# The first transfers of a recommender tower in another order, and its wrapped rows stored from the gathered tile

## The edit

The copy of the wrapped rows from DRAM to DRAM, which units 3 to 31 used, is gone, with its semaphores: all units now store their wrapped rows from the gathered tile, in three more transfers behind the store of the rows, as units 0 to 2 already did. The replicated rows of unit 0 are loaded right behind its pairs, ahead of the store of unit 1. The load of unit 1's hidden rows and the store of unit 3's rows stand ahead of the load of unit 1's replicated rows. The eight loads of the tower's weights move from ahead of the loop to the end of its turn 1.

```diff
--- before.py
+++ after.py
@@ -24,8 +24,7 @@
 HOP = 20
 ROWS = FIELDS + HOP + CYC - 1
 STORED = FB * FG
-DIRECT_UNITS = 3
-FIRST_WRAPS = [(STORED, 0, 1, S, P), (STORED + FB - 1, 1, 5, 0, P), (STORED + 5 * FB - 1, 5, 6, 0, (ROWS - STORED - 5 * FB + 1) * S)]
+WRAPS = [(STORED, 0, 1, S, P), (STORED + FB - 1, 1, 5, 0, P), (STORED + 5 * FB - 1, 5, 6, 0, (ROWS - STORED - 5 * FB + 1) * S)]
 
 GI, SI = 8, 5
 GJ, TJ = 16, 4
@@ -121,7 +120,6 @@
         w1_parted = sem("w1_parted")
         gathered = [sem(f"gathered{q}") for q in range(EB)]
         x_stored = [sem(f"x_stored{q}") for q in range(EB)]
-        x_wrapped = [sem(f"x_wrapped{k}") for k in range(2)]
         near_in = sem("near_in")
         own_in = sem("own_in")
         hop_in = sem("hop_in")
@@ -147,10 +145,7 @@
         y_stored = sem("y_stored")
 
         def stored(u):
-            return 16 * sum(1 + (len(FIRST_WRAPS) if v < DIRECT_UNITS else 0) for v in range(u % EB, u + 1, EB))
-
-        def wrapped(u):
-            return 16 * sum(v >= DIRECT_UNITS for v in range(u % 2, u + 1, 2))
+            return 16 * (1 + len(WRAPS)) * (u // EB + 1)
 
         block = ctx.enter_context(nc.Block())
 
@@ -183,24 +178,12 @@
                 sp.wait_ge(gathered[q], 16 * FG * (u // EB + 1))
                 sp.dma_start(bass.AP(x_dram.tensor, u * X_UNIT, [[DIM, P], [FB * U, FG], [1, DIM]]),
                              emb[q][:, :, :]).then_inc(x_stored[q], 16)
-                if u < DIRECT_UNITS:
-                    for row, g0, g1, p0, p1 in FIRST_WRAPS:
-                        sp.dma_start(bass.AP(x_dram.tensor, u * X_UNIT + row * U, [[DIM, p1 - p0], [FB * U, g1 - g0], [1, DIM]]),
-                                     emb[q][p0:p1, g0:g1, :]).then_inc(x_stored[q], 16)
-
-            def wrap_x(u):
+                for row, g0, g1, p0, p1 in WRAPS:
+                    sp.dma_start(bass.AP(x_dram.tensor, u * X_UNIT + row * U, [[DIM, p1 - p0], [FB * U, g1 - g0], [1, DIM]]),
+                                 emb[q][p0:p1, g0:g1, :]).then_inc(x_stored[q], 16)
+
+            def load_pair(u):
                 sp.wait_ge(x_stored[u % EB], stored(u))
-                sp.dma_start(bass.AP(x_dram.tensor, u * X_UNIT + STORED * U, [[U, ROWS - STORED], [1, U]]),
-                             bass.AP(x_dram.tensor, u * X_UNIT + (STORED - FIELDS) * U, [[U, ROWS - STORED], [1, U]])
-                             ).then_inc(x_wrapped[u % 2], 16)
-
-            def wait_x(u):
-                sp.wait_ge(x_stored[u % EB], stored(u))
-                if u >= DIRECT_UNITS:
-                    sp.wait_ge(x_wrapped[u % 2], wrapped(u))
-
-            def load_pair(u):
-                wait_x(u)
                 if u:
                     sp.wait_ge(factor_moved, FACTOR_AT["hop", u - 1, 0] + 1)
                 sp.dma_start(own[:], bass.AP(x_dram.tensor, u * X_UNIT, [
@@ -232,29 +215,29 @@
                 sp.dma_start(hid_rep[u % 2][:], bass.AP(h_dram.tensor, u * H_UNIT, [
                     [TJ * U, GJ], [0, GI], [1, TJ * U]])).then_inc(hid_in[u % 2], 16)
 
+            def load_tower():
+                sp.dma_start(wt1_sb[0:HALF, 0, :], w_top1[0:HALF, :]).then_inc(mlp_in, 16)
+                sp.dma_start(wt1_sb[:, 1, :], w_top1[HALF:HALF + P, :]).then_inc(mlp_in, 16)
+                sp.dma_start(wt1_sb[HALF:DIRECT_DENSE, 0, :], w_top1[HALF + P:, :]).then_inc(mlp_in, 16)
+                sp.dma_start(wt2_sb[:], w_top2.rearrange("(k p) m -> p k m", p=P)).then_inc(mlp_in, 16)
+                sp.dma_start(wt3_sb[:], w_top3).then_inc(mlp_in, 16)
+                sp.dma_start(bt1_sb[:], b_top1).then_inc(mlp_in, 16)
+                sp.dma_start(bt2_sb[:], b_top2).then_inc(mlp_in, 16)
+                sp.dma_start(top0[HALF:DIRECT_DENSE, :], dense_t).then_inc(mlp_in, 16)
+
             store_x(0)
             load_pair(0)
+            load_feat(0)
             store_x(1)
             load_pair(1)
-            load_feat(0)
             store_x(2)
             load_pair(2)
+            load_hidden(1)
+            store_x(3)
             load_feat(1)
-            store_x(3)
-            wrap_x(3)
-            sp.dma_start(wt1_sb[0:HALF, 0, :], w_top1[0:HALF, :]).then_inc(mlp_in, 16)
-            sp.dma_start(wt1_sb[:, 1, :], w_top1[HALF:HALF + P, :]).then_inc(mlp_in, 16)
-            sp.dma_start(wt1_sb[HALF:DIRECT_DENSE, 0, :], w_top1[HALF + P:, :]).then_inc(mlp_in, 16)
-            sp.dma_start(wt2_sb[:], w_top2.rearrange("(k p) m -> p k m", p=P)).then_inc(mlp_in, 16)
-            sp.dma_start(wt3_sb[:], w_top3).then_inc(mlp_in, 16)
-            sp.dma_start(bt1_sb[:], b_top1).then_inc(mlp_in, 16)
-            sp.dma_start(bt2_sb[:], b_top2).then_inc(mlp_in, 16)
-            sp.dma_start(top0[HALF:DIRECT_DENSE, :], dense_t).then_inc(mlp_in, 16)
-
             for u in range(UNITS):
                 if 0 < u < UNITS - 1:
                     load_feat(u + 1)
-                if u + 1 < UNITS:
                     load_hidden(u + 1)
                 if u + 3 < UNITS:
                     load_pair(u + 3)
@@ -262,7 +245,8 @@
                     store_hidden(u + 2)
                 if u + 4 < UNITS:
                     store_x(u + 4)
-                    wrap_x(u + 4)
+                if u == 1:
+                    load_tower()
 
             sp.wait_ge(mlp_act, GROUPS * ROUNDS)
             sp.dma_start(out.rearrange("b o -> o b"), y_sb[:]).then_inc(y_stored, 16)
```

## The program it belongs to

```python
e = jnp.stack([tbl_0[ids[:, 0]], ..., tbl_38[ids[:, 38]]], axis=1)      # (1024, 39, 16)
z0 = jnp.einsum('bid,bjd->bdij', x0, x0).reshape(B, D, F0 * F0)         # x0 = e
cur0 = jax.nn.relu(jnp.einsum('bdk,kl->bld', z0, W0))                   # W0 (1521, 128)
next_h, direct0 = jnp.split(cur0, 2, axis=1)
z1 = jnp.einsum('bid,bjd->bdij', x0, next_h).reshape(B, D, F0 * Fk)
cur1 = jax.nn.relu(jnp.einsum('bdk,kl->bld', z1, W1))                   # W1 (2496, 128)
z = jnp.sum(jnp.concatenate([direct0, cur1], axis=1), axis=-1)          # (1024, 192)
h = jnp.concatenate([z, dense_ctx], axis=1)
h = jnp.maximum(h @ W_top1 + b_top1, 0.0)
h = jnp.maximum(h @ W_top2 + b_top2, 0.0)
y = h @ W_top3
```

## Where the time went without the edit

| | before |
|---|---|
| time, median of 3 runs | 794.93 us (794.71 to 799.95) |
| profiled execution: time, span | 798.21 us, 796.3 us |
| PE busy | 744.0 us (93%) |
| VectorE (DVE) busy | 720.1 us (90%) |
| ScalarE (ACT) busy | 340.1 us (43%) |
| GpSimd (POOL) busy | 394.4 us (50%) |
| main DMA queue | 71300 packets, 131.74 MB, 67.9% of 16 engines |

### Profiler output for the unedited kernel

How to read it: one execution, slowest core, us unless ns; L and a number is a source line. 1 busy time by engine, 2 the same in 40 slices (tenths; PEclk the granted TensorE clock), 3 DMA queues, 4 the chain that set the end, 5 groups by cost and what they waited for, 6 DMA issues and landing times.

```text
span 796.3 us, 7060 instructions
## 1 busy us (share of the span) xinstructions
PE 744.0 (93%) x2384; PEld 430.3 (54%) x2384; DVE 720.1 (90%) x515; ACT 340.1 (43%) x442; POOL 394.4 (50%) x324
## 2 busy tenths in 40 slices
PE   0846899999999999999999999999999999999997
PEld 0313355555655565556655566556655566556655
DVE  1128399999999999999999999999999999999993
ACT  1012254444444455444444455444544454444542
POOL 6777788765755555566565554566555400000000
PEclk9976899999999999999999999999999999999999
DMA  4486888887777778877777778877777777875500
GB/s 124 120 185 156 188 209 194 189 190 185 195 182 186 181 179 199 206 187 171 182 176 187 181 185 191 208 193 171 175 182 181 180 183 188 202 200 119 126 0 1
DMA packets 81881, 136.16 MB, mean 171 GB/s; under 512 B 52731, under 2 KB 59310, under 8 KB 69908
## 3 DMA queue, kind: packets, MB, share of 16 engines
q1 hardware_dynamic: 71300, 131.74, 67.9%
q0 software_dynamic: 10240, 2.64, 2.8%
q10 hardware_dynamic: 304, 1.31, 0.7%
HBM read 128.71 MB, written 8.20 MB: 172 GB/s over the span
## 4 chain that ended last, share of the span: by engine, by line
PE 78%; ACT 0%; issue 0%; DVE 0%
PE cur L486 27%; PE cur L473 11%; PE cur L496 9%; PE cur L492 9%; PE cur L491 9%; PE cur L476 8%; PE mlp_ps L518 2%; PE mlp_ps L510 2%; PE mlp_ps L525 0%; ACT act L287 0%; ACT h L322 0%; DVE top L439 0%; ACT h L327 0%; ACT low L331 0%
## 5 line engine op out<-in xcount | busy, mean ns | idle before, releaser
L164 POOL DMA_INDIRECT emb<-table,ids_sb x320 | 394.2, 1232 | 232.3 <-DMA x_dram<-emb 137.9
L486 PE MATMUL cur<-zp,w_sb 128*128 128x512 f32 x576 | 271.4, 598 | 8.4 <-DVE zp L422 8.1
L294 ACT ACTIVATE z_hi<-zs 128x1536 fp32r<-128x1536 f32 (+1 forms) x128 | 176.7, 1380 | 108.1 <-DVE zs L415 105.6
L430 DVE TENSOR_TENSOR z_lo<-zs,z_hi 128x1536 fp32r<-128x1536 f32 (+1 forms) x128 | 205.6, 1606 | 12.2 <-ACT z_hi L294 12.2
L415 DVE TENSOR_TENSOR zs<-feat_rep,factor 128x1536 f32<-128x1536 f32 (+1 forms) x128 | 205.1, 1602 | 4.0 <-ACT factor L314 4.0
L491 PE MATMUL cur<-z_hi,w_hi 128*128 128x512 f32 x352 | 190.6, 542 | 2.2 <-ACT z_hi L294 2.2
L422 DVE TENSOR_TENSOR zp<-feat_rep,factor 128x1024 f32<-128x1024 f32 (+1 forms) x128 | 171.0, 1336 | 0.0
L486 PEld LDWEIGHTS cur<-zp,w_sb 128*128 128x128 f32 x576 | 109.3, 191 | 111.6 <-issue 101.0
L314 ACT ACTIVATE factor<-hid_rep 128x512 f32<-128x512 f32 x128 | 76.8, 601 | 168.9 <-DVE z L401 107.2
L492 PE MATMUL cur<-z_hi,w_lo 128*128 128x512 f32 x352 | 139.7, 397 | 0.0
L473 PE MATMUL cur<-z,w_sb 117*128 117x512 f32 x256 | 121.0, 617 | 10.3 <-DVE z L401 10.3
(11 more groups left out here) (26 smaller groups left out, 199.2 us busy)
## 6 DMA issues: line engine op xcount, KB each, us to landing
feat_rep<-x_dram SPq DMA_DIRECT2D x32, 1280.0 KB, 8.5
hid_rep<-h_dram SPq DMA_DIRECT2D x31, 1024.0 KB, 13.0
near<-x_dram SPq DMA_DIRECT2D x32, 936.0 KB
own<-x_dram SPq DMA_DIRECT2D x32, 234.0 KB
hop<-x_dram SPq DMA_DIRECT2D x32, 234.0 KB
emb<-table,ids_sb POOLq DMA_INDIRECT x320, 6.7
h_dram<-act SPq DMA_DIRECT2D x30, 128.0 KB, 5.3
x_dram<-emb SPq DMA_DIRECT2D x32, 80.0 KB, 5.5
```

What stands on the lines that cost most here:

```text
L164: nc.gpsimd.indirect_dma_start(emb[q][:, g, :], None, table, bass.IndirectOffsetOnAxis(ids_sb[:, u * FG + g:u * FG + g + 1], 0)).then_inc( ...
L294: nc.scalar.activation(z_hi[n % HI_BUFS][:, 0:SPLIT[t], :], zs[n % ZS_BUFS][:, 0:SPLIT[t], :], ACT.Copy).then_inc(hi_made, 1)
L430: nc.vector.tensor_tensor(z_lo[n % LO_BUFS][:, 0:SPLIT[t], :], zs[n % ZS_BUFS][:, 0:SPLIT[t], :], z_hi[n % HI_BUFS][:, 0:SPLIT[t], :].bitc ...
L486: last = nc.tensor.matmul(cur1[:], w1_sb[:, P_AT[t] + s, :], zp[n % ZP_BUFS][:, s, :], start=t == 0 and s == 0, stop=False)
```

## Timing with the edit

The kernel now needs 0.7% less time.

Over 16 runs of each, the kernel after takes 792.91 us (788.55 to 794.86) and the kernel before 797.98 us (793.29 to 805.82): a ratio of 0.993 with a 95% interval of 0.9905 to 0.9955. The change is a gain of about 5 us, within 1%. The profiled executions have spans of 796.3 us before and 791.1 us after.

A forecast was written before the change was run, and what follows sets the result against it. TensorE was taken to bound the kernel from about 100 us; before that, idle time of 3.19 and 3.07 us and 2.79 us of low clock sum to 9.05, which off 794.93 gives 785.9: forecast 786 us, between 780 and 794.

The forecast's parts named there:

- a sum of 9.05 us: Before 100 us: 3.19 and 3.07 us of idle PE plus 2.79 us from a low clock, taken off 794.93 us.
- What bounds the kernel, and where the change can act: TensorE bounds from about 100 us, busy 618.54 of 620 us; the change can gain only before that.
- The waits that go: Before 100 us: transfer waits of 4.66 us (unit 2's far pairs) and 4.80 us (unit 3's factor) go.
- 3.19 and 3.07 us of TensorE idle: PE idle in 69 to 76 us (3.19) and in 92 to 100 us (3.07), expected to go.
- 2.79 us of a low clock: Between the two idle windows: 7.34 us of work at a clock of 0.62 would take 4.55 at full clock.
- The start of layer 1: First product of layer 1 stays put: unit 1's pairs some us later, but the hidden rows' store meets less traffic.
- The wraps as 64-byte pieces: Steady part: 704 pieces per unit instead of one copy, 3.0 us more, fitting the 5.0 us the DMA engines have left.
- My way to a slower kernel: Pieces make pair loads late in every unit, 1 us each for 29 units: 815 us; slower by over 1% had 0.07.

## Looking back

### Why the prediction failed, and on which step

The forecast was 786 us, most likely faster by over 1%, from a sum of 9.05 us. Measured were 792.91 us, inside the range of 780 to 794, at a ratio of 0.993 (0.9905 to 0.9955): about 5 us, within 1%. The main cause of the gain is that the pair rows of units 2 and 3 come in time, which takes 9.85 us out of the ramp, the stretch before the steady part; the main cause of its being about half of what was forecast is that unit 0's replicated rows now hold up the gather of unit 1, and layer 1 starts 4.63 us later.

That the time lies inside the range says little for the mechanism. The sum was taken off 794.93 us, the median of three runs, and the range reached up to 794, so nearly any gain fell into it. Over 16 runs the kernel before takes 797.98 us, from which the same sum gives 788.9.

- **What bounds the kernel, and where the change can act: right.** I had TensorE as the limit from about 100 us on, and the change at work only before that. From 110 to 720 us TensorE is busy for 608.62 of 610 us before and 608.60 after. All of the difference lies before unit 3's first product, which starts at 100.08 us before and at 94.86 after; from there to the end both profiled executions take 696.2 us. In the first three units of that stretch, 22.37 us each, it is rather VectorE that sets the pace: it has no idle time from 100 to 720 us, and TensorE's 1.4 us of idle lie there. That gives TensorE a little room: in one kernel (the replicated rows behind unit 1's store, all else as before) unit 3's first products took 5.80 us instead of 3.67, and the rest of the span was 696.2 us all the same.
- **The waits that go: right, and the sum of them nearly so.** I had counted 3.19 and 3.07 us of TensorE idle and 2.79 us of a low clock, 9.05 in all. From the start of layer 1 to unit 3's first product the kernel before takes 37.39 us (62.69 to 100.08) and the kernel after 27.54 (67.32 to 94.86): 9.85 less. All six profiled executions in which both waits are gone, and no products are added, take 27.53 or 27.54 us there. In that kernel with the replicated rows behind unit 1's store and all else as before, where unit 2's wait alone is gone, it is 31.20, so 6.19 us are unit 2's (my 3.19 and 2.79) and 3.66 unit 3's (my 3.07). With the whole order of the change but the DRAM copy of the wraps put back, the ratio was 0.9942 and unit 3's first product came at 94.82, so it is the order that does it.
- **The start of layer 1: wrong, and this is the step that failed.** I left it where it was: unit 1's pairs would come some us later, and the store of the hidden rows would meet less traffic to make up for it. I had reckoned with unit 1's pairs queueing behind the replicated rows; I hadn't seen that the gather of unit 1, on another queue, would wait for them too. Its rows were stored at 39.34 us instead of 32.23, its pairs loaded at 43.40 instead of 35.85, its layer 0 began at 53.87 instead of 45.69. Of those 7.11 us 1.54 are a later issue by GpSimd in that one execution; in a second one of the same kernel it issued as early as before, and the store still came at 39.71 us and layer 1 at 67.98. The store of the hidden rows did land sooner (2.5 us after its issue instead of 10.7), but their load is issued only after unit 1's last factor, which was moved at 52.31 us, and landed at 59.9, 1.0 us later than before. The other 3.7 us are the ReLU of unit 1: it stands ahead of the hidden factors on ScalarE and came at 62.39 us, as it needs unit 1's late layer 0. So layer 1 started at 67.32 us instead of 62.69. So the sum is 9.85 less 4.63, 5.22 us, and the spans differ by 5.2.
- **What shows it.** In the five profiled executions with all 1280 KB loaded ahead of unit 1's store (two of them of the kernel after), that store was issued at 37.5 to 39.7 us; in the eight others, the kernel before among them, at 31.5 to 34.0. From GpSimd's last piece of that gather to the store it is 7.8 to 10.1 us in the five and 1.5 to 3.5 in the eight. One of these eight has the load at the same place with 80 KB instead of 1280, and there the store came at 33.99. And the kernel after with this one load put between unit 1's store and unit 1's pairs started layer 1 at 62.69, where I had left it, and unit 3's first product at 90.23; it took 789.22 us at a ratio of 0.9898 (0.9866 to 0.993), and 789.6 us at 0.9877 (0.9834 to 0.9919) in a second session. That is 9.1 and 10.3 us below the kernel before beside it, as the sum of 9.05 said: it held for a kernel that doesn't have this one collision.
- **The wraps as 64-byte pieces: right that they fit.** They are 672 pieces for a unit and not the 704 that I had counted (the three stores carry 32, 6 and 4 KB), so the share was 2.9 us and not 3.0. Alone they gave a ratio of 0.9986 (0.9958 to 1.0013), with the DMA engines busy for 0.78 of 110 to 720 us as before. My way to a slower kernel, pair loads late by 1 us in every unit, didn't come.

The gather and the replicated rows are on different queues, and the gather ends at about the time at which these rows land, but not at it. The gather of unit 1 was through at 39.34 us with the rows at 39.2 in the kernel after, and at 39.71 with the rows at 40.5 in its second execution; with this load alone moved in the kernel before, it was through at 39.34 and the rows landed at 41.1. Before the change the gather of unit 2 was through at 50.48 us and the hidden store at 50.9, with the rows at 50.7.

The Trainium skill, "DMA: Bandwidth & Descriptors", section "Queues, rings and completion order", says that the queues share the same DMA engines, which take turns between them, and that the write which reports a transfer done lands only after every earlier write of that engine, in whichever queue. The traces agree with it as far as they go: transfers of other queues were held while the load was in flight. The 1.7 us by which the gather could end ahead of the load show that it does not simply stand behind the whole of it. Whether the gather's own bytes were late or only the report of them, no run here separates.

### What to carry to other kernels

A big load moved ahead delayed here not only what stood behind it on its own queue but also what another queue had in flight, until about its landing. Before moving one, list what is under way while it will be in flight (8 to 16 us for these 1280 KB) and who waits for it. Here it cost layer 1 4.63 us right ahead of a gather's end, and 0.4 to 1.7 us in all one step later, behind that unit's store and well ahead of the next gather's end. When a sum of removed waits is made, the start of the stretch it is counted from has to be a term too, with its own chain of transfers, and not a constant.

### What the runs showed of the hardware

- SP can stand still in the issue of a transfer without any wait of the program: the three small stores of wrapped rows took 1.69 us to issue for unit 0 before the change, but 11.81 us for unit 3 when only the wraps were changed, with unit 2's pair loads and a 1280 KB load issued in the 5 us ahead of them. In two other kernels (the replicated rows put back behind unit 1's pairs, and put later still) they took 10.89 and 11.21 us. Taking SP's wait of 13.3 us for the store away gave back only 2.7 of it: unit 3's pairs were issued 17.98 us behind the store of its rows instead of 20.67.
- At the very end TensorE waits some 3.5 us in three short pieces for the last sums and activations, and the last layers of the tower then run at either clock: the products of its second layer took 2.05 us in the profiles of before and after (a granted clock of 1.00) and 3.78 us in four others (0.50 in the one read), after the same wait of 1.23 us. The four are the kernels with the load moved alone, put back, put still later, and with products added to keep TensorE busy; no edit of theirs acts there. With the third layer's 1.01 instead of 0.60 us that is some 2 us of the spread between executions. The rows of the kernel with the added products, read for the clock:

```profile
787.13 3.78 PE L502 MATMUL mlp_ps<-h,wt_sb 128*128 128x128 f32 x16 [1.23 <-ACT h L306]
791.62 1.01 PE L509 MATMUL mlp_ps<-h,wt_sb 128*1 128x128 f32 x4 [0.71 <-ACT h L311]
```
